# The last pair's maxima and shift ahead of the first group's layer norm on VectorE, the second group's statistics behind the last addition

### Which function is being tuned?

```python
x = x + jnp.tanh(g_xattn[0]) * _L0_xattn_ref(_layernorm(x), ctx, ctx)      # 16 heads, softmax over 64 keys, causal
x = x + jnp.tanh(g_ffn[0]) * _L0_ffn_ref(_layernorm(x), Wr, Wg, Wu, Wd, Sg, Su, Sd, Wsg)  # 8 experts, top 2, and a shared one
x = x + jnp.tanh(g_xattn[1]) * _L1_xattn_ref(_layernorm(x), ctx, ...)
x = x + jnp.tanh(g_ffn[1]) * _L1_ffn_ref(_layernorm(x), w_gate, w_up, w_down)

# in the first: query row q sees key k where k <= q + (64 - 256), all others get -10000
scores = jnp.where(ki <= qi, scores, -10000.0)
attn = softmax(scores)        # rows 0 to 191 of a batch see no key: all weights are 1/64
```

### What does the change do?

On VectorE the statistics and norm of group 0 leave the turn of the third pair (i = 2) and go into and behind the turn of the last pair (i = 3). The statistics of group 1 leave their place behind the loop and go behind the last pair's additions. On GpSimd the reciprocal root for group 0 goes behind the power of the keys, and the last split of the loop waits for the router weights' low part in place of the last sums.

```diff
@@ VectorE, loop over the pairs of the first attention
                 if i + 2 < NG:
                     stats_a(i + 2)
                     aggr_a(i + 2)
-                elif i == NG - 2:
+                elif i == NG - 1:
                     wait(dve, done("a_xn"), 2 * NG)
                     rows_stats(0)
                     rows_aggr(0)
                 sums_a(i)
                 if i + 2 < NG:
                     norm_a(i + 2)
-                elif i == NG - 2:
-                    rows_norm(0)
-            rows_stats(1)
-            rows_aggr(1)
+            rows_norm(0)
             dve.wait_ge(done("late_hi"), 1)
             dve.tensor_tensor(rw_lo[:], rw_raw[:], rw_hi[:].bitcast(F32), ALU.subtract).then_inc(done("late_lo"), 1)
             rows_lo(0, 0, bank[4])
             rows_lo(0, 1, bank[6])
             means_in(NG - 1)
             attended_in(NG - 1)
+            rows_stats(1)
+            rows_aggr(1)
@@ GpSimd, the same loop
                 if i + 1 < NG:
                     rsqrt_a(i + 1)
-                else:
-                    pool_rsqrt(pool, MOE, 0)
                 pool.wait_ge(done("k_sq"), i + 1)
                 power(pool, k_ss[:, i:i + 1], k_ve[:, i:i + 1], k_r[:, i:i + 1], rms_eps, i + 1, "k_r")
                 if i + 2 < NG:
                     keys_a(i + 2)
                 if i == NG - 1:
-                    pool.wait_ge(done("a_sm"), NG)
+                    pool_rsqrt(pool, MOE, 0)
+                    pool.wait_ge(done("late_lo"), 1)
                 pool_split0(pool, i)
```

### What does the profiler show before the change?

The page is one execution under the profiler, slowest core; times in us unless marked ns, Lnnn a source line. Parts: engine busy times, 40 slices in busy tenths (PEclk is TensorE's granted clock), DMA queues, the critical chain, the costliest instruction groups (busy, mean ns, idle before and its releaser), DMA issues. The chain is left out here.

```text
span 525.1 us, 8322 instructions
## 1 busy us (share of the span) xinstructions
PE 466.6 (89%) x2688; PEld 366.2 (70%) x2688; DVE 298.9 (57%) x657; ACT 239.5 (46%) x481; POOL 186.3 (35%) x216
## 2 busy tenths in 40 slices
PE   0688689999997999999997679998799999999995
PEld 0455468778885777777775557777588888888884
DVE  2678887864342434434337599989753444443332
ACT  0374656432324444454422579888633333323322
POOL 1783233055660544535335767864100000000000
PEclk9998799999999999999999799999999999999999
DMA  7991045552223344343145711100000000010011
GB/s 279 353 342 45 1 99 137 123 154 74 81 92 111 92 143 126 107 141 112 58 91 121 144 32 31 32 1 2 1 1 1 0 20 22 0 40 1 0 41 40
DMA packets 35414, 43.18 MB, mean 82 GB/s; under 512 B 10832, under 2 KB 29136, under 8 KB 35248
## 3 DMA queue, kind: packets, MB, share of 16 engines
q1 hardware_dynamic: 30400, 27.83, 18.4%
q0 software_dynamic: 4272, 12.49, 8.4%
q10 hardware_dynamic: 704, 2.38, 1.2%
HBM read 26.05 MB, written 16.63 MB: 81 GB/s over the span
## 5 line engine op out<-in xcount | busy, mean ns | idle before, releaser
L2107 POOL DMA_INDIRECT rows_y<-y_e,target x39 | 37.5, 963 | 65.9 <-ACT y_e L1298 64.9
L1451 DVE TENSOR_TENSOR h_sb<-s_sb,wide 128x512 f32<-128x512 f32 x32 | 22.0, 688 | 65.7 <-PE wide L406 53.1
L865 PE MATMUL wide<-wx,xe 128*128 x156 | 53.1, 463 | 1.4 <-ACT xe L1285 1.3
L404 PE MATMUL wide<-f_xt,w_hi 128*128 128x512 f32 (+1 forms) x128 | 51.3, 401 | 0.5 <-DVE f_xt L1400 0.5
L1040 ACT ACTIVATE s_sb<-wide 128x512 f32<-128x512 f32 x32 | 19.1, 598 | 71.3 <-PE wide L406 71.3
L406 PE MATMUL wide<-f_xt,w_lo 128*128 128x512 f32 (+1 forms) x128 | 50.0, 390 | 0.0
L405 PE MATMUL wide<-f_xt,w_hi 128*128 128x512 f32 (+1 forms) x128 | 49.8, 389 | 0.0
L2100 POOL DMA_INDIRECT slots_x<-xn,slot x32 | 32.8, 1025 | 39.1 <-DVE slot L1794 22.4
L1260 ACT ACTIVATE s_sb<-wide 128x512 f32<-128x512 f32 x24 | 14.4, 598 | 53.2 <-PE wide L406 44.7
L865 PEld LDWEIGHTS wide<-wx,xe 128*128 128x128 f32 x156 | 29.1, 190 | 12.7 <-issue 2.8
L404 PE MATMUL wide<-xt,ws_hi 128*128 128x512 f32 x88 | 35.1, 399 | 0.6 <-DVE s_sb L1721 0.6
(11 more groups left out here) (238 smaller groups left out, 1205.2 us busy)
## 6 DMA issues: line engine op xcount, KB each, us to landing
slots_x<-fill SPq DMA_DIRECT2D x1, 5070.0 KB, 24.9
x_in<-slots_x SPq DMA_DIRECT2D x19, 260.0 KB, 2.9
stage<-in_ffn_w SPq DMA_DIRECT2D x8, 384.0 KB, 3.4
x_sb<-rows_y POOLq DMA_DIRECT2D x6, 512.0 KB, 6.7
stage<-in_moe_w SPq DMA_DIRECT2D x6, 384.0 KB, 7.7
wx<-in_moe_w SPq DMA_DIRECT2D x10, 128.0 KB, 2.4
ctxv<-in_ctx_v ACTq DMA_DIRECT2D x1, 1024.0 KB, 8.3
y<-rows_y SPq DMA_DIRECT2D x4, 256.0 KB, 8.7
```

Of the source, the lines that this page charges most:

```text
L404: pe.matmul(dst, w_h, m_h, start=first, stop=False)
L865: mm = pe.matmul(bank[i % 2][:, 0:GU], xe[:, i % 3, kk * P:(kk + 1) * P], wx[:, bass.ds(at_expert[i] + kk * GU, GU)], start=kk == 0, stop= ...
L1451: dve.tensor_tensor(h_sb[:, c % 2, :], s_sb[:, c % 2, :], bank[2 + c % 2][:, :], ALU.mult) .then_inc(done(p + "t"), 1)
L2107: pool.indirect_dma_start(out=rows_y, out_offset=bass.IndirectOffsetOnAxis(ap=target[:, i:i + 1], axis=0), in_=y_e[:, i % 4, :], in_offset ...
```

### What were the times without the change?

| | before |
|---|---|
| median of 3 runs | 528.84 us |
| profiled execution, its time | 526.9 us |
| profiled execution, its span | 525.1 us |
| PE (TensorE matmul) busy | 466.6 us, 89% |
| DVE (VectorE) busy | 298.9 us, 57% |
| ACT (ScalarE) busy | 239.5 us, 46% |
| POOL (GpSimd) busy | 186.3 us, 35% |

### What did the forecast say?

VectorE was taken as the limit around the change, then TensorE from the first logits on. Delays of 1.4 and 1.1 us summed to +2.5 us, some perhaps regained, for a forecast of 530.8 us, range 527.0 to 534.0.

### What happened to the run time?

The edit cost 0.78% of the run time.

| | before | after |
|---|---|---|
| first comparison, median | 526.39 us (12 runs) | 531.27 us (12 runs) |
| ratio of the runs, 95% interval | | 1.0078 [1.0041, 1.0116] |
| second comparison, median | 527.15 us (19 runs) | 529.84 us (10 runs) |
| ratio of the runs, 95% interval | | 1.0049 [1.0012, 1.0086] |
| profiled execution: time, span | 526.9, 525.1 us | 531.28, 529.5 us |

The kernel became slower in both comparisons, by 0.5 to 0.8%, some 2.6 to 4.1 us. The runs of one kernel spread over 7 us, so the terms are read from traces, and the ratios decide only on their sum.

A forecast was written before the change was run, and what follows sets the result against it.

The forecast's parts named there:

- The maxima were to start 3.0 us earlier: VectorE, last pair: without statistics, aggregation and norm ahead, maxima, shift and exponential start 3.0 us earlier, off the end-setting path.
- The transposes of group 0, and with them product, addition and logits, were to be 1.4 us later: TensorE: group 0's transposes wait for a norm ending near 65.9 us and start 1.4 us later than at 64.49.
- with it product, copies, last addition and the logits: Behind group 0's transposes: these steps all start later by the same 1.4 us.
- its case of 535 us: VectorE, 3 us behind, delays shared expert's products; idle TensorE's clock stays low: 535 us; slower by over 1%: 8%.
- the full clock as a possible gain: Group 0's transposes at full clock (eight took 1.94 us, later 1.03); with group 1's delay also absorbed, near 528 us.
- Group 1's norm, now behind the last addition, was to hold the second transposes for 1.1 us: Norm ends about 5.3 us after logits start; TensorE, there after 4.2 us, waits 1.1 us before group 1's transposes.
- the four terms given: Group 1's statistics, reciprocal root and norm behind the last addition: 1.4 + 0.4 + 1.4 (estimate for GpSimd) + 1.4 us.
- what might be regained: Part of the +2.5 us, won back by later idle time of VectorE or by transposes at the full clock.
- The second term of the forecast: TensorE's wait of 1.1 us for group 1's norm ahead of the second transposes.

### Why the prediction's number was right and two of its steps were not

**The main cause.** The change wins 3.2 us on the last pair's maxima (6.68 to 3.51 us after that pair's masks), but the pair's product with the values stands on TensorE behind the transposes of group 0, and those now wait for a norm that ends 13.64 us after the masks in place of 6.76, and so start 1.2 us later. TensorE is idle for 5.5 us right ahead of those transposes, where before it was idle for 3.8 us ahead of earlier work, and its clock is still low under the means that follow the product. The router's first logits, from which TensorE is busy nearly all the time up to the experts, start 2.0 to 2.5 us later. With group 0's part of the change alone they start 2.5 us later and the time is 2.6 us longer (ratio 1.0049 [1.0017, 1.0082]). With the whole change, and TensorE's and ScalarE's order changed so that the product comes ahead of those transposes, the logits start 3.2 to 3.5 us earlier than in the changed kernel, and the time is that of the kernel before (ratio 1.0006 [0.9970, 1.0043], against 1.0078 and 1.0049 for the change).

**The maxima were to start 3.0 us earlier and this was not to help the end.** Right: 3.2 us, and none of it arrived. The trace shows why in one line: TensorE waits 5.46 us for the norm of group 0, although the last pair's probabilities are ready: with their product put ahead of that wait it started 6.6 us earlier. The Trainium skill says the same of the queue, in "PSUM — Partial Sum Buffer", section "Engine vs sequencer instructions": matmuls start and complete in program order. By that rule a product that is ready waits behind transposes that are not, and the trace agrees with its 5.46 us.

**The transposes of group 0, and with them product, addition and logits, were to be 1.4 us later.** Both kernels were traced twice. The first traces differ in the clock under the logits, the second ones both have it low there and are the fairer pair. Times are counted from the start of the last pair's masks. The transposes came 1.26 and 1.23 us later, near the forecast. The step "with it product, copies, last addition and the logits" was sized too small: the logits came 2.47 us later in the first pair and 1.99 in the second. The rest is TensorE's granted clock: before, it rose in time for the means (1.12 us for them), in the changed kernel it stayed at 0.50, the 1.2 GHz level, while they ran (1.84 and 2.08 us). In the second pair it is the 0.76 us that the delay grows from transposes to logits. With the idle 5.5 us filled by products that nobody reads the transposes took 1.09 us and the means 1.13, and the logits came 2.0 to 2.25 us earlier. The prediction had named the low clock in its case of 535 us and the full clock as a possible gain, but its sum had no term for either. A reason for one stood in the trace of before: group 0's transposes took 1.94 us and the same eight of the second turn 1.03. What it did not consider is the order: before, the transposes of the last pair's probabilities took 1.96 us at the low clock between the idle stretch and group 0's transposes; in the changed kernel they run ahead of the idle stretch, and group 0's are the first work behind it. The Trainium skill, "TensorE: Matmul & The Clock Gate", Part 1: The HAM clock gate, says that idle TensorE is throttled to half its clock and that activity releases it. The traces agree: 0.50 after 3.8 and after 5.5 us without work, 1.00 with that time filled.

**Group 1's norm, now behind the last addition, was to hold the second transposes for 1.1 us.** This step failed. The norm was as late as forecast: it ended 5.3 us after the logits start in all five traces with group 1's statistics moved (the four terms given add up to only 4.6 us; before, VectorE ended the last addition 0.64 us after the logits' start, which the sum does not name). But the second transposes were not waiting for it. With the statistics of group 1 moved alone, TensorE came to them at 76.47 us, 0.36 us after the norm had ended at 76.11, and did not wait. The prediction took the 4.2 us of logits and gate products ahead of them from one trace in which they ran at the full clock; in all five they took 5.7 to 6.0 us, part of it at the low clock, and hid the norm (in a second trace of the kernel before, 5.6). What the move costs is seen later: TensorE waited 0.3 to 0.6 us for the low parts of group 1 ahead of its logits, and with this move alone the scatter of the routed rows (the first of 32 indirect DMAs on GpSimd) began 0.8 us later than in the second trace of before. The timed runs give the move alone more than that: 1.0056 [1.0025, 1.0086], or 2.9 us, as much as group 0's part alone. So group 1's move does cost time; where the rest of these 2.9 us arises is not shown.

**The sum.** Summed were +2.5 us, of 1.4 and 1.1, and the forecast 530.8 us took off another 0.5 for what might be regained; the second pair of traces has +2.76 at the scatter, of 1.23 for the transposes, 0.76 for the clock under the means, 0.18 up to the second transposes, and 0.59 behind them. The second term of the forecast was wrong and nearly as large as the two terms that it left out, the clock under the means and the wait behind the second transposes (1.35 us together), so the total came out near by luck. The measured 531.27 us lies 0.5 above the forecast 530.8; but the same comparison had 526.39 for the kernel before, 2.5 below the 528.84 from which the forecast started. The change cost 4.1 us by the first ratio and 2.6 by the second.

**What stays open.** Why the times do not follow the logits in two of the kernels. With the idle stretch filled, the logits start as early as before (19.09 us after the masks, against 19.11), yet the time is 1.0112 [1.0050, 1.0174] of before, more than with the change alone. In its trace the loss lies behind the scatter's start, from where it took 422.0 us to the end, against 415.3 and 416.9 in the two traces of before. With group 1's part alone the logits are not delayed, and the time is 2.9 us longer. So the start of the logits is shown to matter by the kernel with the product first, and it is not all that matters.

The first pair of traces differs by 4.61 us at the scatter, 1.6 of them because the kernel before there had the full clock under its logits and gate products (4.2 us up to the second transposes) and the changed one had not (5.8 us). A second trace of the kernel before took 5.6 us for them, so this varies with the execution. Whether the change also makes such stretches more frequent is not shown.

The timed executions of all kernels follow their mean granted clock: a straight line through 109 of them, with one level for each kernel, gives 0.39 us for 0.001 of mean clock. At a mean clock of 0.980 it puts the changed kernel 2.75 us over the one before (529.07 against 526.32), close to the 2.76 of the second pair. It puts group 1's move alone at +0.6 and group 0's alone at +1.65, where their ratios say 2.9 and 2.6 us, and the kernel with the filled gap at +6.2. A kernel that makes the clock low also lowers this mean, so the line takes out a cost of the change together with what varies by itself; it does not tell them apart.

### What carries over to other kernels?

Before work is moved forward on one engine, find the next instruction that consumes it on the next engine and what stands in that engine's queue ahead of it: here a product that was ready waited behind transposes that the same move had made later. An idle stretch of TensorE can cost more than its own length when what follows it is on the path: here transposes that began 1.23 us later made the logits 1.99 us later, with the means at the lower clock. Look at which work stands right behind the stretch, and take its price from a row at each level. The spacing of two steps on TensorE from a single trace is not a constant of the kernel: two traces of the same kernel here had 4.2 and 5.6 us between the same two steps.

### What did the runs show of the hardware that was not expected?

- The same program, with TensorE doing the same work at the same distances (product at 14.31 and 14.34 us after the masks, logits at 18.87 and 19.11), had a granted clock of 1.00 under its first logits in one execution and 0.56 to 0.59 in another. The Trainium skill, "TensorE: Matmul & The Clock Gate", Part 1: The HAM clock gate, calls the number of slow matmuls at a kernel's start run-variable. These two traces show the like in the middle of a kernel: none of the first matmuls at the logits was slow in one, and six or seven were in the other.
- The low level came in two separate stretches in several traces: in the second trace of the kernel before, 0.50 from 60 to 64 us, 1.00 from 66 to 68, and 0.59 again from 68 to 70 with 2.41 us without work on TensorE ahead of the logits.
- 32 indirect DMAs of the scatter took 47.3, 48.5 or 50.8 us from the start of the first to the start of the last, in traces whose GpSimd instructions are the same there; the longest had a gap of 3.42 us behind the seventh DMA where another had 2.07. What makes the gap was not tried.
